# Counting sort's scatter: the last 8 of 56 tiles are sent in later phases

**Profiler page.** The page is one execution under the profiler, slowest core; times in us unless marked ns, Lnnn a source line. Parts: engine busy times, 40 slices in busy tenths (PEclk is TensorE's granted clock), DMA queues, the critical chain, the costliest instruction groups (busy, mean ns, idle before and its releaser), DMA issues. The chain is left out here.

```text
span 21542.3 us, 197155 instructions
## 1 busy us (share of the span) xinstructions
PE 5321.5 (25%) x48714; PEld 4627.1 (21%) x48910; DVE 13673.9 (63%) x35861; ACT 4845.1 (22%) x6432; POOL 13014.6 (60%) x13769
## 2 busy tenths in 40 slices
PE   2566500000000300006222263222452222630002
PEld 2444300000000300004222263222452222620001
DVE  7888733323332288886788884888866888933332
ACT  0344300000000288872000072000350000720000
POOL 0577777777777376652777705777327776037774
PEclk7888855555555555556555586555775555865555
DMA  3111122212221044441566683333663333932221
GB/s 135 43 46 47 42 56 52 52 46 53 53 52 46 24 151 151 145 143 51 169 186 188 185 311 103 103 103 104 206 217 94 103 104 104 327 137 52 51 52 37
DMA packets 1347154, 2327.82 MB, mean 108 GB/s; under 512 B 964979, under 2 KB 978560, under 8 KB 1334410
## 3 DMA queue, kind: packets, MB, share of 16 engines
q1 hardware_dynamic: 876650, 1339.12, 18.6%
q0 software_dynamic: 438176, 568.82, 12.0%
q10 hardware_dynamic: 32256, 419.08, 4.8%
HBM read 1341.14 MB, written 984.90 MB: 108 GB/s over the span
## 5 line engine op out<-in xcount | busy, mean ns | idle before, releaser
L1170 POOL DMA_INDIRECT rows<-table,index x4704 | 4440.9, 944 | 1790.3 <-issue 1500.1
L2261 POOL DMA_INDIRECT rows<-table,index x4704 | 4499.3, 956 | 1556.2 <-issue 1526.7
L1192 DVE TENSOR_TENSOR_SCAN rows<-keep,carry,rows 128x28 f32<-128x28 f32 x10752 | 1930.5, 257 | 4015.2 <-DMA rows<-table,index 4015.2
L2312 PE MATMUL row_sums<-masked,own_low 128*128 128x98 f32 x9408 | 1508.5, 340 | 4607.3 <-DVE masked L2363 4607.3
L2312 PEld LDWEIGHTS row_sums<-masked,own_low 128*128 128x128 f32 x9408 | 1485.6, 254 | 4630.5 <-issue 4630.5
L1006 POOL DMA_INDIRECT src_spare<-send,rank_i x1568 | 1507.5, 961 | 1091.8 <-DVE rank_i L920 606.1
L2335 DVE TENSOR_TENSOR_SCAN own<-keep,carry,fill 128x28 f32<-128x28 f32 x10752 | 1930.4, 264 | 13.5 <-DMA fill<-fill 13.5
L1273 PE MATMUL extra<-carry,spills 128*128 128x64 f32 x1176 | 270.6, 423 | 6589.6 <-DVE spills L1256 6589.6
L1663 POOL DMA_INDIRECT rows<-table,index x1568 | 1484.1, 947 | 533.0 <-issue 488.8
L1247 POOL DMA_INDIRECT rows<-scanned,index x588 | 557.9, 949 | 2059.0 <-ACT index L1235 1881.6
L1273 PEld LDWEIGHTS extra<-carry,spills 128*128 128x128 f32 x1176 | 257.2, 330 | 6603.4 <-issue 6603.4
(11 more groups left out here) (378 smaller groups left out, 17582.3 us busy)
## 6 DMA issues: line engine op xcount, KB each, us to landing
scanned<-sums ACTq DMA_DIRECT2D x56, 4620.0 KB
rows<-table,index POOLq DMA_INDIRECT x10976
scanned<-rows SPq DMA_DIRECT2D x168, 896.0 KB
fill<-fill SPq DMA_DIRECT2D x168, 896.0 KB, 7.8
xrows<-rows SPq DMA_DIRECT2D x168, 896.0 KB
rows<-xrows SPq DMA_DIRECT2D x168, 896.0 KB, 4.7
low<-low_maps SPq DMA_DIRECT2D x168, 896.0 KB
scanned<-y ACTq DMA_DIRECT2D x168, 896.0 KB
```

The costliest lines, as they stand in the source:

```text
L1170: pool.indirect_dma_start(out=rows[s][:, k, :], out_offset=None, in_=table, in_offset=at_rows(index[s][:, k:k + 1])).then_inc(c.gathered[s ...
L1192: st.mark(nc.vector.tensor_tensor_scan(rows[s][:, :, f], keep[s][:], rows[s][:, :, f], carry[:, f:f + 1], ALU.mult, ALU.add))
L2261: pool.indirect_dma_start(out=rows[s][:, k, :], out_offset=None, in_=c.table2, in_offset=at_rows(index[s][:, k:k + 1])).then_inc(c.gathere ...
L2312: last = nc.tensor.matmul(row_sums[:, 0:NC], own_low[:, k, :], masked[:, k, :], start=False, stop=False, skip_group_check=True)
```

**Starting point.**

| what | value |
|---|---|
| time, median of 3 runs (lowest, highest) | 21543.91 us (21543.11, 21564.9) |
| the profiled execution: its time, its span | 21544.12 us, 21542.3 us |
| VectorE (DVE) busy | 13673.9 us, 63% |
| GpSimd (POOL) busy | 13014.6 us, 60% |
| TensorE (PE) matmuls busy | 5321.5 us, 25% |
| ScalarE (ACT) busy | 4845.1 us, 22% |
| the sort's 1568 scatters, L1006: first and last start | 657.2 us, 2659.5 us |
| the same: busy, mean of one | 1507.5 us, 961 ns |
| mean granted TensorE clock | 0.603 |

**Task.**

```python
x = layernorm(x + cheb(x, src, dst))          # degree norm, segment_sum(msg, dst) twice, relu(Xt @ W + b)
x = layernorm(x + attention(x, src, dst))     # 5 heads, softmax over the edges of dst
# diffusion, 3 rounds: the only layer that sums by src (row = src, col = dst)
mask   = clip(sigmoid(log_alpha(x[row], x[col])) * 1.5 - 0.45, 0, 1)
rowsum = segment_sum(mask, row) + 1e-6
x      = segment_sum((mask * dinv[row] * dinv[col])[:, None] * x[col], row)
x = layernorm(x + relation(x, src, dst, edge_type_16))
```

**Modification.** The ranks and records of the last 8 tiles (`LATE`) are kept in SBUF (`late_rank`, `late_send`; ScalarE copies the records at the phase's start). The phase's own loop on GpSimd covers 48 tiles. `send_late` issues the other 8 x 28 = 224 transfers inside later phases: 20 in the reading of the list by `dst`, 12 in the Chebyshev layer's first table, 8 in its third vector phase, 100 in its projection, 30 in its layer norm, 44 in the attention scores' projection, 10 in the attention tables. The reading of the list by `src` moves behind the attention layer and waits for these transfers.

```diff
...
 LOGB = 7
+LATE = 8
 
...
     W = G * P
+    ON = EIT - LATE // 2
     with ExitStack() as ctx:
...
                 act.wait_ge(c.dve_step.sem, c.dve_step.at(4))
-                with act.Fori(0, EIT) as i:
+                def add_up(i, s):
+                    act.wait_ge(c.computed[s].sem, c.computed[s].at(i))
+                    for k in range(K):
+                        q = k % G
+                        act.wait_ge(c.compared.sem, c.compared.at(2 * K * i + (K * s + k + 1)))
+                        nc.scalar.activation(over[k % 2][:, 0:P * q + P], same[k % 2][:, 0:P * q + P], ACT.Relu,
+                                             bias=minus[:], accum_out=ahead[s][:, k:k + 1]).then_inc(c.summed.sem, 1)
+
+                nc.scalar.activation(c.late_send[:], recs[:, 2 * K * ON:EC, :], ACT.Copy).then_inc(c.act_gave.sem, 1)
+                with act.Fori(0, ON) as i:
                     for s in range(2):
...
                             .then_inc(c.staged[s].sem, 1)
-
-                        act.wait_ge(c.computed[s].sem, c.computed[s].at(i))
-                        for k in range(K):
-                            q = k % G
-                            act.wait_ge(c.compared.sem, c.compared.at(2 * K * i + (K * s + k + 1)))
-                            nc.scalar.activation(over[k % 2][:, 0:P * q + P], same[k % 2][:, 0:P * q + P], ACT.Relu,
-                                                 bias=minus[:], accum_out=ahead[s][:, k:k + 1]).then_inc(c.summed.sem, 1)
+                        add_up(i, s)
+                with act.Fori(0, LATE // 2) as j:
+                    for s in range(2):
+                        add_up(j + ON, s)
 
...
 
-                def finish(st, i, s):
+                def finish(st, i, s, late_at):
 
...
                     st.then(nc.vector.tensor_tensor(rank[:], rank[:], ahead[s][:], ALU.add))
-                    dve.wait_ge(c.gathered[s].sem, c.gathered[s].at(16 * K * i))
-                    nc.vector.tensor_copy(rank_i[s][:], rank[:]).then_inc(c.computed[s].sem, 1)
-
-                def both_slots(st, i, last):
+                    if late_at is None:
+                        dve.wait_ge(c.gathered[s].sem, c.gathered[s].at(16 * K * i))
+                        nc.vector.tensor_copy(rank_i[s][:], rank[:]).then_inc(c.computed[s].sem, 1)
+                    else:
+                        nc.vector.tensor_scalar(c.late_rank[:, bass.ds(late_at + s * K, K)], rank[:], 0.0, None, ALU.add)\
+                            .then_inc(c.computed[s].sem, 1)
+
+                def both_slots(st, i, last, late_at=None):
                     for s in range(2):
...
                             choose(i, s, g)
-                        finish(st, i, s)
+                        finish(st, i, s, late_at)
 
                 prepare(0, 0, 0)
-                with dve.Fori(0, EIT - 1) as i:
+                with dve.Fori(0, ON) as i:
                     st = Steps(dve, c.dve_step, i, 2 * (3 * NG + 1))
                     both_slots(st, i, False)
-                st.close(EIT - 1)
+                st.close(ON)
+                with dve.Fori(0, LATE // 2 - 1) as j:
+                    st = Steps(dve, c.dve_step, j, 2 * (3 * NG + 1))
+                    both_slots(st, j + ON, False, 2 * K * j)
+                st.close(LATE // 2 - 1)
                 st = Steps(dve, c.dve_step)
-                both_slots(st, EIT - 1, True)
+                both_slots(st, EIT - 1, True, 2 * K * (LATE // 2 - 1))
 
...
             def _(pool):
-                with pool.Fori(0, EIT) as i:
+                with pool.Fori(0, ON) as i:
                     for s in range(2):
...
                 for s in range(2):
-                    pool.wait_ge(c.gathered[s].sem, c.gathered[s].at(16 * K * EIT))
+                    pool.wait_ge(c.gathered[s].sem, c.gathered[s].at(16 * K * ON))
         T = 2 * EIT
...
             c.fetched[s].counted(16 * EIT)
-            c.gathered[s].counted(16 * K * EIT)
-            c.staged[s].counted(EIT)
+            c.gathered[s].counted(16 * K * ON)
+            c.staged[s].counted(ON)
             c.computed[s].counted(EIT)
...
         c.pe_gave.counted(1)
+        c.act_gave.counted(1)
         c.pieces_made.counted(NG * T)
...
 
-def read_order(c, order, neighbours):
+def send_late(c, pool, n):
+
+    for k in range(c.sent_late, c.sent_late + n):
+        pool.indirect_dma_start(out=c.late_to, out_offset=at_rows(c.late_rank[:, k:k + 1]),
+                                in_=c.late_send[:, k, :], in_offset=None).then_inc(c.moved_by_pool.sem, 16)
+    c.sent_late += n
+    c.moved_by_pool.counted(16 * n)
+
+
+def read_order(c, order, neighbours, late=0, sent=False):
 
...
                 st.close()
+                send_late(c, pool, late)
 
...
             def _(sp):
+                if sent:
+
+                    sp.wait_ge(c.moved_by_pool.sem, c.moved_by_pool.at(0))
                 sp.dma_start(recs[:], records(order.list)).then_inc(c.loaded[0].sem, 16)
...
 
-def project(c, sources, weights, finish, finish_steps):
+def project(c, sources, weights, finish, finish_steps, late=0):
 
...
 
+            @block.gpsimd
+            def _(pool):
+                send_late(c, pool, late)
+
             @block.tensor
...
 
-def vector_phase(c, work, stores=()):
+def vector_phase(c, work, stores=(), late=0):
 
...
             st.close()
+
+        @block.gpsimd
+        def _(pool):
+            send_late(c, pool, late)
 
...
 
-        vector_phase(c, first_table, [(node_rows(c.table), agg[:])])
+        vector_phase(c, first_table, [(node_rows(c.table), agg[:])], late=12)
         edge_sum(c, order, c.from_src, c.table, c.scanned, c.carry)
...
 
-        vector_phase(c, third)
+        vector_phase(c, third, late=8)
 
...
 
-        project(c, [c.x, x1, agg], [c.w0a[:], c.w0b[:]], finish, 2)
-        vector_phase(c, lambda nc, st, by_act: layer_norm(c, nc, st, by_act, c.x, x1, norm))
+        project(c, [c.x, x1, agg], [c.w0a[:], c.w0b[:]], finish, 2, late=100)
+        vector_phase(c, lambda nc, st, by_act: layer_norm(c, nc, st, by_act, c.x, x1, norm), late=30)
 
...
 
-    project(c, [c.x], [c.wa[:]], finish, 1)
+    project(c, [c.x], [c.wa[:]], finish, 1, late=44)
 
...
 
-    vector_phase(c, work, [(node_rows(c.table1), rows[:]), (node_rows(c.a_dst_d), a_dst[:])])
+    vector_phase(c, work, [(node_rows(c.table1), rows[:]), (node_rows(c.a_dst_d), a_dst[:])], late=10)
 
...
         c.carry = c.sb("carry", [P, D])
+        c.late_rank = c.sb("late_rank", [P, LATE * K], I32)
+        c.late_send = c.sb("late_send", [P, LATE * K, 2], I32)
+        c.late_to = by_src.spare
+        c.sent_late = 0
         c.table = c.dram("table", [NP, D])
...
 
-        read_order(c, by_dst, dst_side)
-        read_order(c, by_src, src_side)
+        read_order(c, by_dst, dst_side, late=20)
         chebyshev_layer(c, by_dst)
         attention_layer(c, by_dst)
+        read_order(c, by_src, src_side, sent=True)
         diffusion_layer(c, by_src)
```

**After the run.** About level: a run takes 0.34% less time than it did.

| what | before | after |
|---|---|---|
| time, median (lowest, highest) | 21544.39 us (21543.11, 21564.9), 6 runs | 21473.88 us (21468.13, 21495.86), 6 runs |
| the profiled execution: its time, its span | 21544.12 us, 21542.3 us | 21495.86 us, 21494.1 us |
| the sort's own scatters: number, last start | 1568, 2659.5 us | 1344, 2377.7 us |
| packets and MB of the instruction queue q14 | 47, 0.39 MB | 459, 3.76 MB |

The ratio is 0.9966, with a 95% interval of 0.9954 to 0.9979: 70.5 us less by the medians. The profiled execution of the changed kernel is its slowest of six, so its trace shows 48 us.

What follows compares the result with a forecast made beforehand. GpSimd's issuing was taken to bound the counting scatter, about 35.5 us a tile. Gains of 83 us less 8, 2.5 and 3 gave about 70 us, so 21,474 us, range 21,454 to 21,502.

Steps and rivals of the forecast that it cites:

- a give-back of 13.5 us: Later phases and overheads: 8 us lost in the list reading, 2.5 in the layer norm, 3 to split loops and transfers.
- 33 us from eight tiles at VectorE's pace: Sort: the last eight tiles, no longer issued there, each save VectorE's 4.1 us wait for lookups, 33 us gained.
- 50 us from the tail: Sort's end: from last ranks ready at 2621.3 to next phase at 2671.3, 50 us that goes whole.
- 224 issues hide where the phase is longer than 1.264 us times their number: Seven later phases: the added issues are hidden where the phase is longer than they are; projection's hundred, 126 us, hidden.
- 8 us lost in the reading by `dst`: Destination list reading, 18.2 us long: twenty issues need 25.3 us and start with it, 8 us lost.
- 2.5 in the layer norm: Layer norm: five passes and small steps, 35.5 us, against 37.9 us for thirty issues, 2.5 us lost.
- the other four have some us to spare: First table, third vector phase, scores' projection and attention tables: room for their issues with some us to spare.
- The moved list reading cost nothing: List reading by `src`, moved behind the attention layer: costs the same at its new place.
- The feared way to the other side: Up to seven phases wait for GpSimd's last transfers to land: 11 us each, 77 us, time about 21,551 us; no chance given.
- The 3 us lost to split loops and to transfers in each other's way: Split loops and transfers obstructing each other: an estimated loss of 3 us.
- 25.3 less 18.2 us: Destination list reading: 25.3 us for twenty issues against its 18.2 us length, put as 8 us lost.

**Why the total was as forecast, and two of its terms were not.**

The prediction was 21,474 us and the time is 21,473.88, but by errors that cancelled: a give-back of 13.5 us was forecast where the trace shows about 52, and a gain of roughly 20 to 40 us elsewhere was not forecast at all. That the number came out is luck.

**What the sort gains: right.** In the kernel before, each tile's ranks waited behind transfers two tiles old, and the phase ended only when the last transfers had landed. Forecast were 33 us from eight tiles at VectorE's pace and 50 us from the tail, in which the last tile's 28 transfers are issued and land after its ranks are ready. Measured: ranks 35.1 us earlier, tail 50.3 us down to 0.8, together 84.6 us. That is the main cause of the gain. Holding back two tiles alone, with their 56 transfers in the projection, began the next phase 59.1 us earlier and made the kernel 63.4 us faster: most of it is the tail, which needs few transfers moved.

**What the later phases give back: wrong by about four times.** The step that failed is that 224 issues hide where the phase is longer than 1.264 us times their number, with 8 us lost in the reading by `dst`, 2.5 in the layer norm, and "the other four have some us to spare". It left out that an issue is held while VectorE runs certain long passes, those with two SBUF inputs above all. In the layer norm three of 30 issues took 6.3, 6.4 and 6.9 us beside passes of 6.69 us, and the phase grew from 36.4 to 58.4 us. The third vector phase, two such passes with eight issues, gave back 9.7 us; the first table 4.9; the reading by `dst` 15.3, with three issues of 2.7 to 2.9 us beside VectorE's passes over the list. Together that is 52 us. The lead of 20 us at the diffusion layer lacks 12 us more: 7 are spread over the 4,300 us of edge sums before the third vector phase, and are absent in the kernel with 24 issues in its norm, whose late issues up to there are the same; 3 stand at the scores, also in kernels with no late issue there; the rest comes after the attention tables. Two runs carry the cause. Six issues fewer in the norm left 50.5 us, where 24 issues by number alone would have hidden in 36.4. With six tiles held back and no issue in a vector phase, these phases fell back to their old lengths and the kernel took 21,437.7 us, 108 us faster than before.

This agrees with the Trainium skill, SBUF — State Buffer, section Who interferes with whom: a VectorE instruction with two SBUF inputs contends with a GpSimd instruction that reads SBUF, the later one blocks fully, and `tensor_reduce` never contends. The trace has both: `TENSOR_TENSOR` passes held the issues, beside each reduction of the same length five issues began at their usual pace. It doesn't show that whichever comes later is held: a pass that began 0.04 us after an issue kept its 6.69 us. The same section of the Trainium skill also infers that `tensor_tensor` takes only the read side and leaves the writing of descriptors alone. That would fit: an issue held by such a pass still took 0.8 us after it, of its 0.96, as if held near its start, where the one beside the copy with one input (4.02 us) took only 0.12 us more. No run tests it.

**What the prediction did not have: the program's shape.** VectorE's sort loop gets a third copy of its body. With that split and the two SBUF tiles alone, nothing sent late, the kernel was 36.6 us faster; with the split alone, 25.7 us (an interval of 0.9978 to 0.9998). In the profiled execution of that last kernel 15.5 us came in the relation layer's last projection from TensorE's clock (1.2 GHz before, 2.4 GHz there) and not from the split. All five profiles with the split, the changed kernel's among them, move 3.7 MB on the instruction queue, nearly all in the three rounds of the diffusion layer; the three without move 0.39 MB, the kernel with two tiles held back among them. So the later loops are fetched anew as they run (about five packets per turn), and VectorE waits 53 to 94 us for it in the first logit loop: all 125 such waits in the five profiles end 1.8 to 2.0 us after the second of two packets has landed. From the start of the diffusion layer to the output, the five win 19 to 41 us on the kernel before, without those 15.5; of the two other kernels, the one with two tiles held back wins 5.6 and the one with the list reading moved loses 1.5. The Trainium skill, Runtime: NRT & Kernel Launch, section Instruction fetch mechanics, says that a taken branch whose target lies outside the two pages held forces a fetch and a stall; the trace agrees with the fetch and the stall, though no run here shows that the branch is the reason. That the first loop still gets shorter is shown in the waits: with split and tiles the wait for gathered rows fell by 92.6 us where the new one is 63.9. In the second and third rounds the same loop fetches as much and wins nothing (1,948 us before, 1,949 to 1,951 in the five). Why the wait for gathered rows falls by more than the new wait adds, and only in the first round, stays open; no run tested it.

The sum by the runs is 84.6 - 52 + 36.6 = 69 us, against 70.5 measured. It mixes profiled executions with medians, so the small difference shows little.

**The other points.** The moved list reading cost nothing, as forecast: alone it took 21,549.1 against 21,546.0 us, an interval of 0.9992 to 1.0012. The feared way to the other side, that phases end only when their late transfers have landed (77 us), did not come: in the reading by `dst` the next phase starts 2.3 us after the last late issue ends, in the layer norm 3.4 us, where the sort, which does wait for landing, needed 10.8 us. The 3 us lost to split loops and to transfers in each other's way have no measured counterpart: the split came with a gain. In the reading by `dst` the prediction's own figures, 25.3 less 18.2 us, give 7 us and not the 8 it used.

**What to carry to other kernels.**

Work put on an idle GpSimd hides only beside VectorE work that leaves it alone: count the long passes with two SBUF inputs, and the long copies, in the phase, one issue per pass, before counting microseconds. When a phase ends in a tail of issues and landings, emptying the tail is worth most: 56 transfers moved won 63.4 us. Moving more pays only where no long pass meets them: 168 transfers so placed won 108 us, 224 placed partly beside such passes 70.5 us. And when a change moves code ahead of a later loop, look at the bytes of the instruction queue and at the loops that were not touched: their time can move by as much as the change does, and a total that matches a forecast does not show that its terms do.

**What the runs showed of the hardware.**

- GpSimd's scatter issue takes 0.96 us alone and 6.3 to 6.9 us when it meets a `TENSOR_TENSOR` or `SCALAR_TENSOR_TENSOR` of 6.69 us from SBUF, of which one passes per such instruction; beside a `TENSOR_REDUCE` of 6.69 us it stays at 0.96 us. Beside a `COPY` of 3.42 us with one SBUF input (f32) one issue took 4.02 us.
- After a phase that GpSimd leaves last, without waiting for landing, the next work starts 2.3 us (reading by `dst`) to 3.4 us (layer norm) after the last issue.
- One more copy of a loop body ahead in VectorE's program took the instruction queue from 0.39 to 3.73 MB and brought stalls of up to 4.8 us in a loop some 8 ms later, each ending 1.9 to 2.0 us after two packets of that queue had landed. The time fell by 25.7 us all the same, an unknown part of it by TensorE's clock.
